# Weight split shared between ScalarE and VectorE and finished earlier, E times y on VectorE, E's loads spread out

### Which function is being tuned?

```python
x = x + _L0_cond_ref(x, cond_1024, ...)   # 64 steps: h = tanh(x_t @ Wx + b + h @ Wh)
x = x + _L1_cond_ref(x, cond_1024, w)     # E = x.reshape(b, 256, 64); einsum("boi,bil->bol", w * y, E), normalised
x = x + _L2_cond_ref(x, cond_1024, ...)   # 64 steps of a GRU, every fourth with an extra tanh layer
x = x + _L3_cond_ref(x, cond_1024, ...)   # 64 steps of a gated recurrence
```

### What does the change do?

The high halves move from VectorE to ScalarE, one in each of the steps 24 to 36, and VectorE makes the low half a step later, so that the split ends in step 37 instead of step 46. The reduction of peaks across partitions is done twice, for the weights and then for the inputs. GpSimd's second reduction stands ahead of its multiplications of E's first half. The last four input peaks are taken in steps 38 to 41, and the activation scale is made in step 44 instead of 33. The eight late products of E's second half with y that GpSimd made go to VectorE, which makes eight before the first evacuation. Groups 8 and later of E are loaded one after each store, and the loads of the last steps stand between the last stores.

```diff
             for g in range(last):
                 store_x1(GROUP * g, GROUP, x1_stored[g % 4])
                 if g >= 1:
+                    if g == 9:
+                        sp.wait_ge(w_lo_ready, CHUNKS)
                     wait_stored(g - 1)
-                if 1 <= g <= 8:
-                    load_e(g - 1, e_first)
-                if g == 12:
-                    sp.wait_ge(w_lo_ready, CHUNKS)
-                    for late in range(8, 12):
-                        load_e(late, e_second)
-                if g > 12:
-                    load_e(g - 1, e_second)
-            wait_stored(last - 1)
-            load_e(last - 1, e_second)
+                    load_e(g - 1, e_first if g <= 8 else e_second)
+            store_x1(GROUP * last, 1, last_stored[0])
+            wait_stored(last - 1)
+            load_e(last - 1, e_second)
+            store_x1(GROUP * last + 1, 1, last_stored[1])
+            store_x1(GROUP * last + 2, 1, last_stored[2])
+            load_e_step(0)
+            load_e_step(1)
+            store_x1(GROUP * last + 3, 1, last_stored[3])
+            load_e_step(2)
+            load_e_step(3)
-            for j in range(GROUP):
-                store_x1(GROUP * last + j, 1, last_stored[j])
-            for j in range(GROUP):
-                load_e_step(j)
...
         def _(pool):
-            pool.wait_ge(peaks, 1)
-            pool.partition_all_reduce(peak_all[:, :], peak[:, :], P, bass.bass_isa.ReduceOp.max
-                                      ).then_inc(peaks_shared, 1)
+            pool.wait_ge(w_peaked, CHUNKS)
+            pool.partition_all_reduce(peak_all[:, 0:CHUNKS], peak[:, 0:CHUNKS], P, bass.bass_isa.ReduceOp.max
+                                      ).then_inc(w_peaks_shared, 1)
+            pool.wait_ge(x_peak, 1)
+            pool.partition_all_reduce(peak_all[:, XP:], peak[:, XP:], P, bass.bass_isa.ReduceOp.max
+                                      ).then_inc(x_peak_shared, 1)
             pool.wait_ge(e_first, 32 * 8)
             for g in range(NG):
-                modulate(0, g, ey_first)
-            pool.wait_ge(e_second, E_SECOND)
-            for g in range(1, NG, 2):
-                modulate(1, g, ey_pool)
+                e = E[:, 0, g * 512:(g + 1) * 512].rearrange("p (l b) -> p l b", b=B)
+                pool.tensor_tensor(e, e, y[:, 0, :].unsqueeze(1).to_broadcast([P, NL, B]), ALU.mult
+                                   ).then_inc(ey_first, 1)
...
         def _(act):
+            def weight_high(c):
+                if c == 0:
+                    act.wait_ge(w_scaled, 1)
+                chunk = slice(c * CW, (c + 1) * CW)
+                nc.scalar.activation(W_hi[:, chunk], W[:, chunk], ACT.Copy, scale=weight_scale(c)
+                                     ).then_inc(w_hi_ready, 1)
...
+                if W_HIGH_AT <= t < W_HIGH_AT + CHUNKS:
+                    weight_high(t - W_HIGH_AT)
...
         def _(dve):
-            def split_weight(c):
-                nc.vector.tensor_scalar(W_hi[:, chunk], W[:, chunk], scale[:, column:column + 1], None, ALU.mult
-                                        ).then_inc(w_hi_ready, 1)
+            def weight_low(c):
                 dve.wait_ge(w_hi_ready, c + 1)
-                nc.vector.scalar_tensor_tensor(W_lo[:, chunk], W[:, chunk], scale[:, column:column + 1],
-                                               W_hi[:, chunk], ALU.mult, ALU.subtract).then_inc(w_lo_ready, 1)
+                nc.vector.scalar_tensor_tensor(W_lo[:, chunk], W[:, chunk], weight_scale(c), W_hi[:, chunk],
+                                               ALU.mult, ALU.subtract).then_inc(w_lo_ready, 1)
...
             def activation_scale():
+                dve.wait_ge(x_peak_shared, 1)
...
-                if 16 <= t < 28:
+                if 16 <= t <= 21:
                     input_peak(t - 12)
-                if t == 28:
-                    share_peaks()
-                if t == 32:
+                if t == 22:
                     weight_scales()
-                if t == 33:
+                if t in (23, 24):
+                    input_peak(t - 13)
+                if W_HIGH_AT < t <= W_HIGH_AT + CHUNKS:
+                    weight_low(t - W_HIGH_AT - 1)
+                if 38 <= t <= 41:
+                    input_peak(t - 26)
+                if t == 42:
+                    share_input_peak()
+                if t == 44:
                     activation_scale()
-                if 34 <= t < 34 + CHUNKS:
-                    split_weight(t - 34)
...
             dve.wait_ge(e_second, E_SECOND)
-            modulate(0)
+            for n in range(8):
+                modulate(n)
             for n in range(NG):
-                if n % 2 == 0 and n + 2 < NG:
-                    modulate(n + 2)
                 evacuate(n)
+                if n + 8 < NG:
+                    modulate(n + 8)
```

More of the change, by code:

```diff
@@ L28 @@
 MODS = 4
+W_HIGH_AT = 24
 E_SECOND = 32 * 7 + 16 * GROUP
@@ L141, in build_kernel @@
         w_peaked = sem("w_peaked")
-        peaks = sem("peaks")
-        peaks_shared = sem("peaks_shared")
+        w_peaks_shared = sem("w_peaks_shared")
+        x_peak = sem("x_peak")
+        x_peak_shared = sem("x_peak_shared")
+        w_scaled = sem("w_scaled")
         scales_ready = sem("scales_ready")
@@ L147, in build_kernel @@
         ey_first = sem("ey_first")
-        ey_dve = sem("ey_dve")
-        ey_pool = sem("ey_pool")
+        ey_second = sem("ey_second")
         mod_sum = sem("mod_sum")
@@ L212, in latent_into, with weight_scale @@
             return start_state[:, :] if s == 0 else h3[:, (s - 1) % 2, :]
+        def weight_scale(c):
+            column = SM if c >= MX0 else SP if c >= P0 else SG if c >= G0 else (SZ, SR, SC)[c // 2]
+            return scale[:, column:column + 1]
         def flat(tile):
@@ L265, in load_e_step @@
                 sp.dma_start(E[at:at + 13:4, 1, :], x1_rows[4 * t:4 * t + 4, :]).then_inc(e_second, 16)
-            for j in range(GROUP):
-                store_x1(GROUP * last + j, 1, last_stored[j])
-            for j in range(GROUP):
-                load_e_step(j)
+            for g in range(last):
+                store_x1(GROUP * g, GROUP, x1_stored[g % 4])
+                if g >= 1:
+                    if g == 9:
+                        sp.wait_ge(w_lo_ready, CHUNKS)
+                    wait_stored(g - 1)
+                    load_e(g - 1, e_first if g <= 8 else e_second)
[9 more added lines that the diff above has]
+            load_e_step(3)
             def store_mod(n):
@@ L470, in widest, with power_of_two @@
                                                ALU.max)
-            def power_of_two(first, end, least, e):
+            def power_of_two(first, end, least, e, known=None):
                 at = slice(first, end)
@@ L476, in power_of_two @@
                                              ALU.bitwise_and))
-                nc.vector.tensor_scalar(scale[:, at].bitcast(I32), power[:, at].bitcast(I32), -1.0,
-                                        float((254 + e) << 23), ALU.mult, ALU.add)
+                found = nc.vector.tensor_scalar(scale[:, at].bitcast(I32), power[:, at].bitcast(I32), -1.0,
+                                                float((254 + e) << 23), ALU.mult, ALU.add)
+                if known is not None:
+                    found.then_inc(known, 1)
                 link(nc.vector.tensor_scalar(undo[:, at], power[:, at], 2.0 ** -e, None, ALU.mult))
@@ L489, in weight_scales @@
             def weight_scales():
-                dve.wait_ge(peaks_shared, 1)
+                dve.wait_ge(w_peaks_shared, 1)
                 for column, first, count in ((SZ, Z0, 2), (SR, R0, 2), (SC, C0, 2), (SG, G0, 4), (SP, P0, 1)):
@@ L493, in weight_scales @@
                 link(widest(SM, MX0, 2))
-                power_of_two(SZ, SA, 2.0 ** -100, W_EXP)
-            def split_weight(c):
-                column = SM if c >= MX0 else SP if c >= P0 else SG if c >= G0 else (SZ, SR, SC)[c // 2]
+                power_of_two(SZ, SA, 2.0 ** -100, W_EXP, w_scaled)
+            def weight_low(c):
                 chunk = slice(c * CW, (c + 1) * CW)
-                nc.vector.tensor_scalar(W_hi[:, chunk], W[:, chunk], scale[:, column:column + 1], None, ALU.mult
-                                        ).then_inc(w_hi_ready, 1)
                 dve.wait_ge(w_hi_ready, c + 1)
-                nc.vector.scalar_tensor_tensor(W_lo[:, chunk], W[:, chunk], scale[:, column:column + 1],
-                                               W_hi[:, chunk], ALU.mult, ALU.subtract).then_inc(w_lo_ready, 1)
+                nc.vector.scalar_tensor_tensor(W_lo[:, chunk], W[:, chunk], weight_scale(c), W_hi[:, chunk],
+                                               ALU.mult, ALU.subtract).then_inc(w_lo_ready, 1)
             def input_peak(g):
@@ L508, in input_peak, with share_input_peak @@
                     "p t c b -> p (t c b)"), AX, ALU.max, apply_absolute_value=True).then_inc(xmax_ready, 1)
```

(9 more changed lines are left out.)

### What did one profiled run look like?

The page is one execution under the profiler, slowest core; times in us unless marked ns, Lnnn a source line. Parts: engine busy times, 40 slices in busy tenths (PEclk is TensorE's granted clock), DMA queues, the critical chain, the costliest instruction groups (busy, mean ns, idle before and its releaser), DMA issues.

```text
span 745.7 us, 24969 instructions
## 1 busy us (share of the span) xinstructions
PE 714.3 (96%) x10580; PEld 673.6 (90%) x10580; DVE 515.2 (69%) x1190; ACT 418.3 (56%) x1072; POOL 399.7 (54%) x493
## 2 busy tenths in 40 slices
PE   9999969599999999999999999999999999999995
PEld 9999969234499999999999999999999999999994
DVE  3686982274367777777777777777777777777774
ACT  2333323900156666666666666666666666666663
POOL 1400750141056666666666666666676667657664
PEclk9999989899999999999999999999999999999998
DMA  9974216344310101101010101101010101100010
GB/s 364 382 236 134 85 57 215 125 173 172 144 56 17 51 17 44 45 23 45 17 44 18 51 17 45 45 24 44 17 46 16 52 16 45 44 3 30 3 38 22
DMA packets 44239, 56.40 MB, mean 76 GB/s; under 512 B 2912, under 2 KB 36448, under 8 KB 43104
## 3 DMA queue, kind: packets, MB, share of 16 engines
q1 hardware_dynamic: 43552, 53.75, 20.3%
q10 hardware_dynamic: 576, 1.06, 0.4%
HBM read 29.63 MB, written 25.17 MB: 73 GB/s over the span
## 4 chain that ended last, share of the span: by engine, by line
PE 86%; DVE 6%; ACT 2%; DMA 2%; issue 2%; SPq 1%; POOL 1%; POOLq 0%; ACTq 0%; DVEq 0%
PE bank L675 86%; ACT bank L408 2%; DVE X L555 1%; DMA x_rows<-X 1%; DVE h_hi L582 1%; DVE W_hi L499 1%; DVE h_lo L609 1%; DVE p_state L582 1%; DMA E<-x_rows 1%; DVE E L560 0%; SPq L233 0%; DVE mod L570 0%; ACT hT L403 0%; ACT outT L408 0%; POOL x_lo L385 0%
## 5 line engine op out<-in xcount | busy, mean ns | idle before, releaser
L675 PE MATMUL bank<-x_hi,W_hi 128*128 128x128 f16 x1536 | 219.5, 219 | 4.0 <-POOL x_lo L385 2.6
L675 PE MATMUL bank<-x_hi,W_lo 128*128 128x128 f16 x1536 | 219.5, 219 | 0.0
L675 PE MATMUL bank<-h_hi,W_hi 128*128 128x128 f16 x1340 | 185.7, 219 | 0.8
L675 PE MATMUL bank<-h_hi,W_lo 128*128 128x128 f16 x1340 | 185.6, 219 | 0.0
L675 PEld LDWEIGHTS bank<-x_hi,W_hi 128*128 128x128 f16 x1536 | 150.2, 98 | 5.5 <-POOL x_lo L385 3.0
L675 PEld LDWEIGHTS bank<-x_hi,W_lo 128*128 128x128 f16 x1536 | 150.3, 98 | 0.0
L675 PE MATMUL bank<-x_lo,W_hi 128*128 128x128 f16 x1536 | 148.5, 219 | 0.0
L408 ACT ACTIVATE bank<-bank,small,undo_sum 128x128 f32<-128x128 f32 x286 | 106.2, 428 | 69.6 <-PE bank L675 68.7
L675 PEld LDWEIGHTS bank<-h_hi,W_hi 128*128 128x128 f16 x1340 | 130.7, 98 | 3.4 <-DVE h_hi L582 3.4
L675 PE MATMUL bank<-h_lo,W_hi 128*128 128x128 f16 x1340 | 129.7, 219 | 3.5 <-DVE h_lo L609 3.5
L675 PEld LDWEIGHTS bank<-h_hi,W_lo 128*128 128x128 f16 x1340 | 131.1, 98 | 0.0
(11 more groups left out here) (88 smaller groups left out, 1319.2 us busy)
## 6 DMA issues: line engine op xcount, KB each, us to landing
l_rows<-mod SPq DMA_DIRECT2D x32, 256.0 KB, 2.0
L1T<-l_rows SPq DMA_DIRECT2D x64, 128.0 KB, 2.1
x_rows<-X SPq DMA_DIRECT2D x30, 256.0 KB, 3.0
E<-x_rows SPq DMA_DIRECT2D x30, 256.0 KB
out_x<-X SPq DMA_DIRECT2D x15, 512.0 KB, 2.7
X<-in_x SPq DMA_DIRECT2D x3, 2048.0 KB, 26.0
E<-in_w SPq DMA_DIRECT2D x1, 1792.0 KB, 17.3
E<-in_w SPq DMA_DIRECT2D x1, 1536.0 KB, 12.1
```

The costliest lines, as they stand in the source:

```text
L675: return nc.tensor.matmul(dst, lhsT, rhs, start=start, stop=True, skip_group_check=True)
```

### What were the times without the change?

| | |
|---|---|
| median of 3 runs | 748.54 us (747.25 to 750.18) |
| the profiled execution | 747.47 us, span 745.7 us |
| mean granted TensorE clock | 0.988 |
| TensorE busy | 714.3 us (96%) |
| VectorE busy | 515.2 us (69%) |
| ScalarE busy | 418.3 us (56%) |
| GpSimd busy | 399.7 us (54%) |

### What happened to the run time?

The kernel now needs 1.7% less time.

The changed kernel takes 735.68 us (median of 4 runs, 735.19 to 736.09), against 747.89 us before in the same comparison. The ratio is 0.9826, 95% interval 0.9801 to 0.9851: 1.7% faster. The profiled execution took 735.19 us, its span is 733.3 us (745.7 before), and the mean granted clock rose from 0.988 to 0.994.

What follows compares the result with a forecast made beforehand. VectorE was taken to set the first recurrence's pace beside GpSimd's products, TensorE before that. From 748.5 us, gains of 9, 1 and 2.5 us gave 736; the forecast was 737 us, range 733.5 to 744.5.

Steps and rivals of the forecast that it cites:

- The main cause: First recurrence beside GpSimd's products of E's first half: moving the whole weight split ahead of them gains 9 us.
- a high half fits into ScalarE's gap between two tanh: First recurrence: ScalarE's idle gap of 1.16 us per step should hold one high half of the weights.
- GpSimd's products of E and y would start near 86 us: Step 44 of the recurrence: GpSimd, now waiting for the input's peak, starts multiplying E's first half only near 86 us.
- The prediction's rival, 744 us: Step 44: nine scale operations and the addition wait 1.49 us each, 15 us, losing 8 us again; no chance given.
- the slack of three steps: Step 44: ScalarE's wait has 5.4 us of slack, absorbing two or three tiny scale operations that wait for GpSimd.
- The end of the recurrence: After the last addition: without the burst of four late loads, stores land sooner and VectorE's 12.3 us wait shrinks; 1 us.
- The modulation: Products of E's second half with y: TensorE's three waits, 3.6 us, go; less the slow clock, 2.5 us gained.
- the slow clock: Modulation, after TensorE's 8.0 us wait: the lower clock stays and takes back part of 3.6 us, leaving 2.5 us.

### Why was the prediction right on the total, and what one term missed?

The prediction's terms, 748.5 less 9, 1 and 2.5 us, give 736 us; it forecast 737, one more, without a term for it. Measured were 735.7 us.

**The main cause** is that the weights' split was taken out of the stretch in which GpSimd multiplies E's first half by y. There VectorE's additions and both its operations of the split last 1.5 to 1.65 us each, as long as one product of GpSimd, and three of them make 4.5 us per step where TensorE's pace is 1.79 us. Ahead of that stretch the same three operations fit into a step. The prediction named this mechanism and its size, 9 us; the last addition starts 9.8 us earlier. That the split's place in time is what counts is shown from both sides. With the high halves back on VectorE but at the new, early time the kernel took 736.3 us and the recurrence lost nothing. With only the high halves moved to ScalarE and the split left at its old time the kernel took 744.3 us, because a VectorE step still needed 3.1 us. ScalarE's part in the split, which gives the change its name, brings nothing once the split is early. The change also let GpSimd's multiplications begin later, at 92.7 us instead of 80.2; the split, over at 76.5 us, is ahead of either, and no run shows what the late start alone does.

The Trainium skill, "SBUF — State Buffer", section "Who interferes with whom", says that a VectorE operation with two inputs in SBUF, or in a mode that uses two ports, shares a port with GpSimd, and that the later of the two waits for the whole instruction of the other. The trace agrees: such an addition lasts 0.42 us alone and up to 1.49 us beside products of 1.45 us.

**The step that a high half fits into ScalarE's gap between two tanh:** right; 0.72 us in a gap of 1.16, and the pace stays at 1.79 us.

**The step that GpSimd's products of E and y would start near 86 us,** since GpSimd now first reduces the peaks of the inputs: wrong; they began at 92.7 us. Two reconfigurations of GpSimd were issued at 85.6 us, right behind the reduction of peaks, and the engine did nothing for the 7 us that followed. The instructions listed under the products' line in the changed kernel:

```profile
L347 POOL TENSOR_TENSOR E<-E,y x16: 1261/1449/1499, 92.7 to 113.2; 128x512 f32<-128x512 f32 x16
L347 POOLq MODIFY_POOL_CONFIG  x2: 85/85/85, 85.6 to 85.6; - x2
```

Before the change the same two reconfigurations stood at 60.8 us, and idle time behind them would have been hidden, since GpSimd waited for E until 80.15 us anyway. The Trainium skill, "GPSIMD Engine Reference", section "2.1 Instruction dispatch", states that the first call to freshly loaded code costs a load of about 6 us that has no row of its own. The trace agrees in kind, with 7.02 us without a row behind the reconfigurations; that they are such a load is not shown by any run here.

The error did no harm. The late start put the making of the activation scale, over at 89.8 us, ahead of the products, so the scale could not collide with them at all; that this part of the forecast came out is luck.

**The prediction's rival, 744 us,** in which all nine small operations of the scale wait 1.49 us each: false. With the scale moved to step 50, in the midst of the products, the kernel took 736.4 us. Only the three that write more than one element per partition got longer (0.23 to 0.43, 0.23 to 1.08 and 0.34 to 1.38 us), and the slack of three steps took that up, as the prediction had expected of "two or three".

**The end of the recurrence:** 1 us forecast for the shorter wait for E, and the wait went from 12.3 to 11.2 us (11.6 to 11.7 in four variants with the same loads). The reason was right too. With E's late loads in a burst again and all else as in the changed kernel, a store on the path took 5.89 us to land instead of 2.98 and the wait was 13.15 us; that kernel took 737.5 us. So on the new, faster recurrence this part is worth 1.5 to 1.9 us.

**The modulation: the step that missed in size.** The prediction took 3.6 us of TensorE's waits for products of E and y as removed and let the slow clock "take some back", 1.1 us, for a gain of 2.5. The waits did go, but the stage from the first such product to the GRU became only 1.2 us shorter (53.87 to 52.69). TensorE now works without a break at the lower clock level for 5.5 us after its idle time. At 1.2 GHz, 5.5 us of work do what 2.75 us do at 2.4 GHz. When TensorE was kept busy through its wait, the clock stayed at 1.00 and the stage took 49.98 us, 2.7 us less. So without waits and without the lower clock the stage is 3.9 us shorter than before, near the prediction's 3.6; the mis-sized term is what the clock takes back, 2.7 us in this profile and not 1.1.

Before the change the lower clock was hidden, as TensorE waited for the products anyway: in three profiles with the products shared between VectorE and GpSimd it lasted 4.0, 4.7 and 6.2 us, and the stage took 53.87, 53.89 and 53.87 us. With the new order it is laid bare. In four profiles it lasted 2.9, 3.9, 4.3 and 5.5 us, and the stage took 51.43, 51.92, 52.10 and 52.69 us: each is the 49.98 us of the busy case and half the time at the lower level, within 0.1 us. So the term is 1.2 to 2.4 us, depending on the execution, and the changed kernel's profile shows its low end. With the products shared again and all else as in the changed kernel, the time was 737.4 us, 1.7 us above the changed one, which lies between.

That the 3.6 us were so near is partly luck. They were read from the waits of the weight loads; the matmuls' own rows show them idle for only 0.92 us behind a product (one wait), and in the changed kernel weight loads wait 1.8 us in all without holding up any matmul.

In sum, in the two profiles the recurrence gave slightly more than its term, the wait for E as much, and the modulation half: 9.8 + 1.0 + 1.2 us, and 0.4 us from the GRU on that nothing in the change explains. That the total is so near owes something to these misses offsetting each other.

### What carries over to other kernels?

When VectorE sets the pace in one stretch only, look at what GpSimd does there and at how long a known operation lasts with and without it: each of VectorE's SBUF operations may cost one whole operation of GpSimd, so their number per step counts, not their work. Moving them in time, to steps where GpSimd is silent, was worth 9.8 us; moving a third of them to another engine in place was worth 6.1 us there and 3.8 us in the total. Where waits of TensorE are removed just behind a long idle time of it, the lower clock that they hid is laid bare: subtract it before counting the gain.

### What did the runs show of the hardware that was not expected?

- GpSimd did nothing for 6.9 to 7.5 us between its reduction across partitions and its next ordinary operation, in all six profiles in which the reduction stands ahead of the products with E already there.
- Beside GpSimd's products a VectorE operation with a scalar on 128x1 kept its 0.15 us; on 128x2 it took 1.08 us and on 128x7 0.43 us, against 0.23 us each alone.
- How long TensorE stays at the lower clock after nearly the same idle time differs between profiles. After 6.15 us idle it was 5.5 us in the changed kernel, and with the high halves back on VectorE, after 6.53 us idle, 2.9 us; the stage then took 51.43 us in place of 52.69. The two stretches of the second profile:

```profile
135.80:138.70 2.90, 2.86 (x4) 1.31 (x5) 2.90 (x5) 2.90 (x4) 0.00 (x0) 0.50 0.00 0
138.70:150.00 11.30, 11.30 (x28) 5.08 (x27) 11.30 (x20) 0.85 (x1) 0.00 (x0) 1.00 0.44 167
```

- The stretch from the GRU to the end, which no variant touches, took 545.8 us in the changed kernel's profile, 546.2 us in those of the kernel before and of two variants, and 547.5 us in those of the four other variants. The mean granted clock from 700 to 730 us was 1.00 in all of the first and 0.94 in these four. So a drop of the clock near the end goes with 1.3 to 1.7 us in some executions and is missing in others. A term of 1 to 2 us is better read from the length of its own stage than from the total.
